# Four layer norms of the first and last tiles split over POOL, DVE and ACT in another way, in a two-layer kernel on one core

## The chip, the cores and the metric

The program runs on one core of a Trainium2 chip. The metric is the device time of one execution in microseconds (us). The core has five engines with queues of their own: PE (TensorE, matrix products and transposes into the PSUM banks), DVE (VectorE), ACT (ScalarE), POOL (GpSimd, which reads and writes SBUF alone) and SP (it issues the DMAs here). Each engine takes its instructions in the written order; engines wait for each other on semaphores.

## The reference

The input is x, 2 rows of 2048 tokens with 128 features in float32: 4096 tokens. Four sublayers follow, each with a residual and a layer norm over the 128 features:

```
x = norm(x + linear_attention(x))     # 16 heads of 8, causal, over 2048 tokens
x = norm(x + int8_linear(x))          # scale = max|x| over ALL tokens / 127
x = norm(x + lstm_like(x))            # gates f i o z; c = f*c + i*z along a row
x = norm(x + moe(x))                  # 8 experts of 176, top 2, and a shared one of 352
```

The int8 layer rounds x/scale to integers, multiplies by an integer weight and scales back. Because the scale is the maximum over all 4096 tokens, no tile of the second sublayer can begin before the attention of the last tile is normed. In the third sublayer the gates come from one product with x, the cell is a scan over a row's 2048 tokens, h = o * tanh(norm(c) * w + b).

## The kernel before

Work goes in 8 tiles of 512 tokens (4 chunks of 128), two tiles per buffer pair. It has three phases.

**Attention**, `attn_tile` on each engine, over 8 tiles of 4 chunks. Per chunk PE computes scores, DVE masks them, PE multiplies by the values, DVE divides (`normalise`), PE transposes and projects, DVE adds the residual and takes the statistics (`residual`). The norm of a tile is done a tile later: DVE's `attn_spread` aggregates the four chunks, POOL's `attn_rstd` computes 1/std and the shift, ACT's `attn_norm` applies them, DVE's `largest` takes the maximum. For the last tile these four steps follow behind the last chunk, all four chunks at once. Then DVE, PE and DVE form the scale over all partitions.

**The ramp**, `ramp` (L230), the same written-out order on all engines: the quantised product, the LSTM and the router of tile 0 and the beginning of tile 1 and 2. Steps are numbered; `first(n)` is step n of `recur` for tile 0, `second(n)` for tile 1, `out(n)` step n of `emit` for tile 0, `rounded(t, n)` a step of `quantise`. Within it tile 0 passes from engine to engine: transposed x to xs (DVE, L1193), xqT (POOL, L886), product (PE, L1544), y_ffn (DVE, L1147 and L1152), norm 0, transpose (PE), x2T_hi and x2T (ACT, L575 and L578), x2T_lo (DVE, L1160), gates f, i, z, o (PE, three products each, with a tanh on ACT), cell (DVE scan), norm 1, tanh, h and y_lstm (DVE), norm 2, transpose, router and MoE.

**The MoE loop**, `moe_tile`, 14 hidden blocks per tile: up-products on PE, silu on ACT, products on DVE (L1285, L1289), hid_hi on ACT (L651), the rest hid_lo on POOL (`block_low`, L901), down-product on PE. Steps of the LSTM of later tiles stand between the blocks. After the last tile come its transposed output, y_moe, norm 3 and the store on SP.

Each of the norms 0 to 3 runs the same way before: DVE's `layer_stats` (L1133) writes four statistics and four aggregates mv; POOL's `norm_std` (L849) computes var_eps, minus, the power rstd (L858, exponent -0.5) and shift; ACT's `layer_norm` (L558) applies scale and shift, one instruction for each chunk of 128 tokens. POOL's queue in the ramp has, behind norm 0 of tile 0, x1_b of tile 1 (L867, x1 plus bias, 128x512) and xqT of tile 1; behind norm 1 of tile 0, xqT of tile 2; behind the attention's last norm, x1_b of tile 0.

The power and what follows it, as written before:

```
nc.gpsimd.tensor_tensor(rstd[k][:], var_eps[k][:], minus_half[:], ALU.pow).then_inc(rs_r[k], 1)
pool.wait_ge(rs_r[k], 2 * t + 1)
settled(pool)
nc.gpsimd.tensor_tensor(shift[k][:], minus[k][:], rstd[k][:], ALU.mult).then_inc(rs_r[k], 1)
```

`settled(eng)` is a no-operation between a wait and the instruction that it holds back.

## Time and profile before

| what | value |
|---|---|
| median of 3 runs | 561.88 us (561.49 to 562.46) |
| the profiled execution's own time | 562.67 us |
| its span, first to last instruction | 560.8 us, 11304 instructions |
| PE busy | 488.9 us (87%) |
| PE weight loads busy | 398.6 us (71%) |
| DVE busy | 398.5 us (71%) |
| ACT busy | 350.4 us (62%) |
| POOL busy | 304.9 us (54%) |
| chain that ended last, by engine | PE 50%, ACT 14%, DVE 13%, POOL 10%, issue 10% |

The page also cuts the span into 40 slices; PE's tenths are `4689999999999335779999999999999999999992`: the threes and the five are the ramp, from about 185 to 240 us. The granted clock of PE is a share of 2.4 GHz; 0.5 is 1.2 GHz. Busy shares are means over the whole span, so what an edit in the ramp is worth is read from the timeline there. Spans on POOL are rough. In the timeline a row merges instructions of one kind that follow each other (x4), and its second number then runs from the first one's start to the last one's end; the text in brackets is the idle time ahead and what ended it.

### The profile page before, as it was taken

The numbers are of one execution on the slowest core, as the hardware profiler recorded it, in microseconds if no ns is written. First come the engines' busy times: TensorE is split into PE (matmuls) and PEld (weight loads), VectorE is DVE, ScalarE is ACT, GpSimd is POOL, SyncE is SP. The second block draws the span as 40 slices with busy tenths as digits, with TensorE's granted clock in tenths as the row PEclk, the third lists the DMA queues.
The fourth block names the chain that finished last, engine by engine and source line by source line (L and its number), as shares of the span: only waits on it lengthen the run. The fifth ranks groups of instructions, "written<-read, shape, count | busy, mean of one in ns | idle before, by whom it ended". The sixth has DMA issues, their size and how long they took to land.

```text
span 560.8 us, 11304 instructions
## 1 busy us (share of the span) xinstructions
PE 488.9 (87%) x3468; PEld 398.6 (71%) x3468; DVE 398.5 (71%) x1109; ACT 350.4 (62%) x758; POOL 304.9 (54%) x417
## 2 busy tenths in 40 slices
PE   4689999999999335779999999999999999999992
PEld 3669999999999223557776767777777767777771
DVE  2456877787787444359678878978977887888571
ACT  3756877776783225445766666667657657756552
POOL 6741651552453223157576667677576676566562
PEclk9789999999999657589999999999999999999998
DMA  5610000000000000000000000000000000000001
GB/s 149 130 38 3 20 4 20 21 20 2 3 2 4 0 0 2 0 0 2 1 2 1 20 1 2 20 1 0 21 1 1 20 1 2 19 2 19 1 1 38
DMA packets 15057, 8.28 MB, mean 15 GB/s; under 512 B 1587, under 2 KB 14998, under 8 KB 14998
## 3 DMA queue, kind: packets, MB, share of 16 engines
q1 hardware_dynamic: 14998, 7.56, 5.1%
q8 instruction: 28, 0.46, 0.3%
q14 instruction: 31, 0.25, 0.2%
HBM read 5.46 MB, written 2.10 MB: 13 GB/s over the span
## 4 chain that ended last, share of the span: by engine, by line
PE 50%; ACT 14%; DVE 13%; POOL 10%; issue 10%; POOLq 1%; DMA 0%; SPq 0%; ACTq 0%; DVEq 0%
PE bank L1351 8%; PE bank L1353 7%; PE bank L1352 7%; PE bank L1347 7%; PE bank L1411 6%; PE bank L1429 5%; PE bank L1454 5%; POOL rstd L858 4%; ACT x L562 4%; POOL hid_lo L901 4%; ACT v_own L480 3%; PE bank L1423 2%; DVE cell L1174 2%; ACT hid_hi L651 2%; ACT c_norm L562 2%
## 5 line engine op out<-in xcount | busy, mean ns | idle before, releaser
L901 POOL TENSOR_TENSOR hid_lo<-hid,hid_hi 128x512 fp32r<-128x512 f32 (+1 forms) x112 | 144.9, 1294 | 101.2 <-ACT hid_hi L651 99.3
L1351 PE MATMUL bank<-x3T_hi,w_hi 128*128 128x512 f32 (+1 forms) x224 | 94.3, 421 | 0.0
L1353 PE MATMUL bank<-x3T_hi,w_lo 128*128 128x512 f32 (+1 forms) x224 | 89.8, 401 | 0.0
L1352 PE MATMUL bank<-x3T_lo,w_hi 128*128 128x512 f32 (+1 forms) x224 | 89.5, 400 | 0.0
L1285 DVE TENSOR_TENSOR gu<-bank,w_bc 128x512 f32<-128x512 f32 x88 | 60.7, 690 | 33.8 <-PE bank L1353 31.7
L1289 DVE TENSOR_TENSOR hid<-gu,bank 128x512 f32<-128x512 f32 x88 | 60.5, 688 | 20.4 <-ACT bank L640 17.9
L640 ACT ACTIVATE bank<-bank 128x512 f32<-128x512 f32 x88 | 51.8, 588 | 35.7 <-PE bank L1353 35.5
L651 ACT ACTIVATE hid_hi<-hid 128x512 fp32r<-128x512 f32 (+1 forms) x112 | 69.9, 624 | 5.0 <-DVE hid L1293 4.3
L1411 PE MATMUL bank<-q_quad,k_heads 128*128 128x256 f32 (+1 forms) x256 | 54.5, 337 | 1.8 <-POOL k_heads L778 1.8
L1006 DVE TENSOR_TENSOR scores<-bank,causal_half 128x384 f32<-128x384 f32 x64 | 35.5, 556 | 24.0 <-PE bank L1411 22.1
L1411 PEld LDWEIGHTS bank<-q_quad,k_heads 128*128 128x128 f32 x256 | 45.7, 195 | 7.0 <-issue 2.2
L1353 PEld LDWEIGHTS bank<-x3T_hi,w_lo 128*128 128x128 f32 (+1 forms) x224 | 42.2, 188 | 10.4
L1352 PEld LDWEIGHTS bank<-x3T_lo,w_hi 128*128 128x128 f32 (+1 forms) x224 | 42.7, 190 | 7.8
L1351 PEld LDWEIGHTS bank<-x3T_hi,w_hi 128*128 128x128 f32 (+1 forms) x224 | 42.3, 189 | 7.7
L1351 PE MATMUL bank<-hid_hi,w_hi 128*128 128x512 f32 (+1 forms) x112 | 45.3, 405 | 2.1 <-POOL hid_lo L901 2.1
L1353 PE MATMUL bank<-hid_hi,w_lo 128*128 128x512 f32 (+1 forms) x112 | 44.2, 394 | 0.0
L1352 PE MATMUL bank<-hid_lo,w_hi 128*128 128x512 f32 (+1 forms) x112 | 44.0, 393 | 0.0
L480 ACT ACTIVATE v_own<-v_tok 32x128 f32<-32x128 f32 x128 | 40.5, 316 | 3.0
L858 POOL TENSOR_TENSOR rstd<-var_eps,minus_half 128x4 f32<-128x4 f32 x32 | 35.0, 1094 | 4.8
L1454 PE MATMUL bank<-scores,v_own 128*36 128x64 f32 (+1 forms) x1024 | 31.3, 213 | 1.8 <-ACT v_own L480 1.8
L786 POOL TENSOR_SCALAR a_var<-a_mv 128x4 f32<-128x4 f32 x8 | 1.6, 195 | 57.6 <-DVE a_mv L1060 57.6
L1454 PEld LDWEIGHTS bank<-scores,v_own 128*36 128x36 f32 x1024 | 27.1, 117 | 7.2 <-ACT v_own L480 2.7
(190 smaller groups left out, 1092.6 us busy)
## 6 DMA issues: line engine op xcount, KB each, us to landing
x_cur<-in_L_attn_x_dram SPq DMA_DIRECT2D x8, 256.0 KB, 2.8
out_dram<-x SPq DMA_DIRECT2D x8, 256.0 KB, 2.2
w_ff<-in_L_ffn_W_dram SPq DMA_DIRECT2D x2, 704.0 KB, 6.0
w_ff<-in_L_ffn_W_dram SPq DMA_DIRECT2D x8, 88.0 KB, 5.1
w_ff<-in_L_ffn_Ws_dram SPq DMA_DIRECT2D x2, 176.0 KB, 6.6
w_nat<-in_L_attn_W_dram SPq DMA_DIRECT2D x1, 256.0 KB, 3.3
w_raw<-in_L_ffn_weight_int_dram SPq DMA_DIRECT2D x1, 128.0 KB, 3.8
w_ff<-in_L_ffn_Ws_dram SPq DMA_DIRECT2D x1, 128.0 KB, 4.8
```

Source lines behind the costliest of these rows:

```text
L480: nc.scalar.activation(v_own[p][32 * r:32 * r + 32, :, QUADS * b:QUADS * (b + 1), r, 0:D], v_tok[p][32 * b:32 * b + 32, :, r::4, 0:D], ACT ...
L640: nc.scalar.activation(ps_g[j % 3][:], ps_g[j % 3][:], ACT.Silu).then_inc(s["silu_ready"], 1)
L651: nc.scalar.activation(hid_hi[b][0:m], hid[b][0:m], ACT.Copy).then_inc(s["hi_ready"], 1)
L858: nc.gpsimd.tensor_tensor(rstd[k][:], var_eps[k][:], minus_half[:], ALU.pow).then_inc(rs_r[k], 1)
L901: nc.gpsimd.tensor_tensor(hid_lo[b][0:m], hid[b][0:m], hid_hi[b][0:m].bitcast(F32), ALU.subtract)\
L1285: nc.vector.tensor_tensor(gu[j % 2][:], ps_u[j % 2][:], w_bc[p][:], ALU.mult)\
L1289: nc.vector.tensor_tensor(hid[b][:], gu[j % 2][:], ps_g[j % 3][:], ALU.mult)\
L1351: nc.tensor.matmul(o, w1, x_hi, start=first, stop=False)
L1352: nc.tensor.matmul(o, w1, x_lo, start=False, stop=False)
L1353: return nc.tensor.matmul(o, w0, x_hi, start=False, stop=last)
L1411: ins = nc.tensor.matmul(ps_scores[h][:, at:at + QUADS * size], k_heads[p][:, 4 * n + b, :, :].rearrange("p r j -> p (r j)"), q_quad[p][:, ...
L1454: ins = nc.tensor.matmul(ps_numT[rows, end - size:end], v_own[p][:, n, QUADS * b + g, :, :].rearrange("p r d -> p (r d)"), scores[h][:, at ...
```

## The change

Tile 0's norms 0, 1 and 2 and the last tile's norm 3 are split anew: DVE computes var_eps (`norm_var`), POOL only the power, DVE the shift and the four multiply-adds (`norm`); for norm 3, chunks 2 and 3 are DVE's and 0 and 1 stay with ACT. The other tiles' norms stay as they are. `norm_at_once(k, t)` says which are meant. In `ramp`, `out(0)` (the cell norm) moves ahead of `second(12, 13)`.

The attention's last tile is normed chunk by chunk: behind each chunk's statistics DVE aggregates and adds eps (`last_norm`), POOL raises one column to the power -0.5, and DVE later computes shift, x1 and the chunk's maximum (`last_largest`). ACT's and POOL's steps for that tile go.

xqT of tile 0 goes from POOL to DVE, as does hid_lo of the very last block (`last_low`). For tile 0, x2T_lo no longer waits for x2T's copy; the copy waits for x2T_lo. The f gate of tile 0 gets another PSUM bank for it. The no-operations ahead of the aggregates of `layer_stats` go. The buffer of the causal mask's source is shared with the scores.

```diff
+        def norm_at_once(k, t):
+            return t == (NT - 1 if k == 3 else 0)
...
             if t == 0:
-                return {15: pb[6], 17: pb[0], 19: pb[1], 21: pb[2]}[step]
+                return {15: pb[4], 17: pb[0], 19: pb[1], 21: pb[2]}[step]
...
             rounded(2, 9)
+            out(0)
             second(12, 13)
-            out(0, 3, 4)
+            out(3, 4)
...
             chunk_turned(NC - 1)
-            attn_norm(NT - 1, 1, 0)
-            attn_norm(NT - 1, 1, 1)
...
                     nc.scalar.activation(x2T_hi[:], ps_a[:], ACT.Copy).then_inc(s["x2hi_ready"], 1)
...
+                    if t == 0:
+                        act.wait_ge(s["x2lo_ready"], 1)
                     nc.scalar.activation(x2T[p][:], ps_a[:], ACT.Copy).then_inc(s["x2T_ready"], 1)
...
+                if norm_at_once(3, t):
+                    if half:
+                        return
+                    act.wait_ge(rs_r[3], 2 * t + 2)
+                    for n in (0, 1):
+                        nc.scalar.activation(x4[:, n, :], y_moe[:, n, :], ACT.Identity, bias=shift[3][:, n:n + 1],
+                                             scale=rstd[3][:, n:n + 1]).then_inc(nm_r[3], 1)
+                    return
...
-            attn_rstd(NT - 1)
+            for n in range(SUB):
+                pool.wait_ge(s["last_var"], n + 1)
+                nc.gpsimd.tensor_tensor(last_rstd[:, n:n + 1], last_var[:, n:n + 1], minus_half[:, 0:1], ALU.pow)\
+                  .then_inc(s["last_rstd"], 1)
...
             def norm_std(k, t, eps):
+                if norm_at_once(k, t):
+                    pool.wait_ge(ve_r[k], 2 * t + 1)
+                    nc.gpsimd.tensor_tensor(rstd[k][:], var_eps[k][:], minus_half[:], ALU.pow).then_inc(rs_r[k], 1)
+                    return
...
-                if step == 9:
+                if step == 9 and t:
                     pool.wait_ge(s["xs_ready"], t + 1)
...
+                if n == NJ * NT - 1:
+                    return
                 pool.wait_ge(s["hi_ready"], n + 1)
...
+            def last_norm(n):
+                c = NC - SUB + n
+                dve.wait_ge(s["astats_ready"], c + 1)
+                nc.vector.bn_aggr(last_mv[:, n, :], a_stats[:, n, :]).then_inc(s["last_mv"], 1)
+                dve.wait_ge(s["last_mv"], n + 1)
+                nc.vector.tensor_scalar(last_var[:, n:n + 1], last_mv[:, n, 1:2], LN_EPS, None, ALU.add)\
+                  .then_inc(s["last_var"], 1)
+
+            def last_largest(n):
+                c = NC - SUB + n
+                y = y_attn[(NT - 1) % 2][:, n, :]
+                dve.wait_ge(s["last_rstd"], n + 1)
+                nc.vector.scalar_tensor_tensor(last_shift[:, n:n + 1], last_mv[:, n, 0:1], -1.0, last_rstd[:, n:n + 1],
+                                               ALU.mult, ALU.mult).then_inc(s["last_shift"], 1)
+                dve.wait_ge(s["last_shift"], n + 1)
+                nc.vector.tensor_scalar(x1_all[:, c, :], y, last_rstd[:, n:n + 1], last_shift[:, n:n + 1],
+                                        ALU.mult, ALU.add).then_inc(s["last_x1"], 1)
+                dve.wait_ge(s["last_x1"], n + 1)
+                nc.vector.tensor_reduce(amax[:, NT - 1 + n:NT + n], x1_all[:, c, :], AX.X, ALU.max,
+                                        apply_absolute_value=True).then_inc(s["amax_ready"], 1)
...
+                    if t == NT - 1 and n > 1:
+                        last_largest(n - 2)
                     if n > 0:
                         residual(t, p, n - 1)
+                        if t == NT - 1:
+                            last_norm(n - 1)
...
             residual(NT - 1, 1, SUB - 1)
-            attn_spread(NT - 1)
-            largest(NT - 1)
...
+            last_largest(SUB - 2)
+            last_norm(SUB - 1)
+            last_largest(SUB - 1)
...
                     dve.wait_ge(st_r[k], SUB * t + n + 1)
-                    dve.wait_ge(ve_r[k], 2 * t)
-                    settled(dve)
+                    dve.wait_ge(rs_r[k], 2 * t)
                     nc.vector.bn_aggr(mv[k][:, n, :], stats[k][:, n, :]).then_inc(mv_r[k], 1)
+
+            def norm_var(k, t, eps):
+                dve.wait_ge(mv_r[k], SUB * (t + 1))
+                dve.wait_ge(nm_r[k], SUB * t)
+                nc.vector.tensor_scalar(var_eps[k][:], mv[k][:, :, 1], eps, None, ALU.add).then_inc(ve_r[k], 1)
+
+            def norm(k, t, dst, src, subs=range(SUB)):
+                dve.wait_ge(rs_r[k], 2 * t + 1)
+                nc.vector.scalar_tensor_tensor(shift[k][:], mv[k][:, :, 0], -1.0, rstd[k][:], ALU.mult, ALU.mult)\
+                  .then_inc(rs_r[k], 1)
+                dve.wait_ge(rs_r[k], 2 * t + 2)
+                for n in subs:
+                    nc.vector.tensor_scalar(dst(n), src(n), rstd[k][:, n:n + 1], shift[k][:, n:n + 1],
+                                            ALU.mult, ALU.add).then_inc(nm_r[k], 1)
...
                     dve.wait_ge(s["x2hi_ready"], t + 1)
-                    dve.wait_ge(s["x2T_ready"], t + 1)
+                    if t:
+                        dve.wait_ge(s["x2T_ready"], t + 1)
...
+                elif step == 9 and t == 0:
+                    dve.wait_ge(s["xs_ready"], 1)
+                    nc.vector.tensor_scalar(xqT[:], xs[:], -MAGIC, None, ALU.add).then_inc(s["xqT_ready"], 1)
...
+            def last_low():
...
+                dve.wait_ge(s["hi_ready"], n + 1)
+                dve.wait_ge(s["lo_ready"], n)
+                nc.vector.tensor_tensor(hid_lo[b][0:m], hid[b][0:m], hid_hi[b][0:m].bitcast(F32), ALU.subtract)\
+                  .then_inc(s["lo_ready"], 1)
```

## Rows read from the trace of the kernel before

**Rows 1.** Stages: us, busy us (instructions) of PE, PEld, DVE, ACT, POOL; PEclk.

```profile
189.00:214.00 25.00, 10.06 (x33) 6.95 (x33) 10.47 (x36) 6.97 (x14) 9.63 (x17) 0.50 0.00 0
...
214.00:236.00 22.00, 12.41 (x41) 8.71 (x42) 9.11 (x26) 10.82 (x22) 4.37 (x10) 0.65 0.01 1
...
249.00:540.00 291.00, 277.12 (x1307) 214.96 (x1308) 235.04 (x593) 192.99 (x383) 193.10 (x223) 1.00 0.02 7
```

**Rows 2.** Timeline, DVE and POOL in a later tile: start us, us, instruction.

```profile
320.04 0.18 DVE L1253 TENSOR_TENSOR in_order<-at_least,rev_index 128x32 f32<-128x32 f32 x1
...
320.19 1.29 POOL L901 TENSOR_TENSOR hid_lo<-hid,hid_hi 128x512 fp32r<-128x512 f32 x1 [1.47 <-ACT hid_hi L651]
...
320.25 1.27 DVE L1255 SCALAR_TENSOR_TENSOR score_e<-above,in_order 128x32 f32<-128x32 f32 x1
```

**Rows 3.** All instructions of line 966: ns min/median/max, first and last start.

```profile
L966 DVE TENSOR_SCALAR exp_q<-exp_q x8: 416/416/2060, 12.1 to 157.5; 128x512 f32<-128x512 f32 x8
```

**Rows 4.** Timeline, last attention tile up to the maximum over tokens.

```profile
183.17 0.29 DVE L1039 TENSOR_TENSOR attn<-bank,rden 128x128 f32<-128x128 f32 x1
...
184.15 0.27 ACT L498 ACTIVATE attnT<-bank 128x128 f32<-128x128 f32 x1
...
185.54 0.67 DVE L1065 TENSOR_REDUCE amax<-x_all 128x1 f32<-128x512 f32 x1
...
188.63 0.29 DVE L1049 TENSOR_TENSOR y_attn<-bank,x_bo 128x128 f32<-128x128 f32 x1 [1.73 <-PE bank L1474]
...
190.44 1.02 POOL L792 TENSOR_TENSOR a_rstd<-a_var,minus_half 128x4 f32<-128x4 f32 x1
...
194.31 0.16 DVE L1117 TENSOR_REDUCE amax<-amax 128x1 f32<-128x8 f32 x1
```

**Rows 5.** Timeline, tile 0 quantised.

```profile
195.99 0.75 DVE L1193 TENSOR_SCALAR xs<-bank,inv_scale 128x512 f32<-128x512 f32 x1
...
196.93 0.62 POOL L886 TENSOR_SCALAR xqT<-xs 128x512 bf16<-128x512 f32 x1 [3.91 <-DVE xs L1193]
```

**Rows 6.** Timeline, tile 0's first norm and the split of its transpose.

```profile
199.71 0.87 DVE L1136 BATCH_NORM_STATS2 stats<-y_ffn 128x6 f32<-128x128 f32 x4
...
200.49 0.40 DVE L1141 BATCH_NORM_AGGREGATE mv<-stats 128x2 f32<-128x6 f32 x4
...
203.00 1.26 POOL L867 TENSOR_TENSOR x_b<-x_all,rows_bc 128x512 f32<-128x512 f32 x1
...
204.23 0.62 POOL L886 TENSOR_SCALAR xqT<-xs 128x512 bf16<-128x512 f32 x1
...
204.87 1.11 PE L1347 MATMUL bank<-ident,x 128*128 128x128 f32 x4 [5.80 <-ACT x L562]
...
206.02 0.60 ACT L575 ACTIVATE x2T_hi<-bank 128x512 fp32r<-128x512 f32 x1 [1.21 <-PE bank L1347]
...
207.19 0.69 DVE L1160 TENSOR_TENSOR x2T_lo<-bank,x2T_hi 128x512 fp32r<-128x512 f32 x1 [5.60 <-ACT x2T L578]
```

**Rows 7.** Timeline, tile 0, cell and LSTM norm: last aggregate, first transpose.

```profile
216.54 0.40 DVE L1141 BATCH_NORM_AGGREGATE mv<-stats 128x2 f32<-128x6 f32 x4
...
220.63 1.09 PE L1347 MATMUL bank<-ident,c_norm 128*128 128x128 f32 x4 [4.07 <-ACT c_norm L562]
...
226.00 0.40 DVE L1141 BATCH_NORM_AGGREGATE mv<-stats 128x2 f32<-128x6 f32 x4
...
230.15 1.11 PE L1347 MATMUL bank<-ident,x 128*128 128x128 f32 x4 [1.23 <-ACT x L562]
```

**Rows 8.** Timeline, the end of the kernel.

```profile
547.31 2.57 POOL L901 TENSOR_TENSOR hid_lo<-hid,hid_hi 128x512 fp32r<-128x512 f32 x2 [0.94 <-ACT hid_hi L651]
...
550.02 0.47 PE L1351 MATMUL bank<-hid_hi,w_hi 128*128 128x512 f32 x1 [0.37 <-POOL hid_lo L901]
...
553.85 0.40 DVE L1141 BATCH_NORM_AGGREGATE mv<-stats 128x2 f32<-128x6 f32 x4
...
556.51 1.65 ACT L562 ACTIVATE x<-y_moe,shift,rstd 128x128 f32<-128x128 f32 x4 [4.92 <-POOL shift L861]
```

More of the change, by code:

```diff
@@ L71, in build_program @@
         SCORES = QUADS * (HALF + 32)
-        causal = sb("causal", [P, HALF])
         causal_half = sb("causal_half", [P, SCORES])
@@ L94, in build_program @@
         w_lo = sb("w_lo", [P, W_COLS], F32R)
-        amax = sb("amax", [P, NT])
+        amax = sb("amax", [P, NT - 1 + SUB])
         amax1 = sb("amax1", [P, 1])
@@ L132, in build_program @@
         scores = [sb1(f"scores{h}", [P, SCORES]) for h in range(2)]
+        causal = scores[0][:, 0:HALF]
         state = sb1("state", [P, 3, QUADS, 64])
@@ L146, in build_program @@
         a_shift = sb1("a_shift", [P, SUB])
+        last_mv = sb1("last_mv", [P, SUB, 2])
+        last_var = sb1("last_var", [P, SUB])
+        last_rstd = sb1("last_rstd", [P, SUB])
+        last_shift = sb1("last_shift", [P, SUB])
         first.close()
@@ L575, in recur @@
                     nc.scalar.activation(x2T_hi[:], ps_a[:], ACT.Copy).then_inc(s["x2hi_ready"], 1)
-                    if not (isinstance(t, int) and t < 2):
+                    if t >= 2:
                         act.wait_ge(s["ylstm_ready"], t - 1)
+                    if t == 0:
+                        act.wait_ge(s["x2lo_ready"], 1)
                     nc.scalar.activation(x2T[p][:], ps_a[:], ACT.Copy).then_inc(s["x2T_ready"], 1)
@@ L602, in emit @@
                 if step == 0:
+                    if norm_at_once(1, t):
+                        return
                     act.wait_ge(s["cnT_ps"], t)
@@ L712, in _ @@
             nc.gpsimd.memset(ident[:], 0.0).then_inc(s["z_set"], 1)
-            nc.gpsimd.memset(causal[:], 1.0).then_inc(s["z_set"], 1)
+            nc.gpsimd.memset(causal, 1.0).then_inc(s["z_set"], 1)
             nc.gpsimd.memset(head_of[:], 1.0).then_inc(s["z_set"], 1)
@@ L896, in block_low @@
                 m = units(j)
+                if n == NJ * NT - 1:
+                    return
                 pool.wait_ge(s["hi_ready"], n + 1)
@@ L1155, in recur @@
                     layer_stats(0, t, lambda n: y_ffn[:, n, :])
+                    if norm_at_once(0, t):
+                        norm_var(0, t, LN_EPS)
+                elif step == 9 and norm_at_once(0, t):
+                    norm(0, t, lambda n: x2[p][:, n, :], lambda n: y_ffn[:, n, :])
                 elif step == 13:
                     dve.wait_ge(s["x2hi_ready"], t + 1)
-                    dve.wait_ge(s["x2T_ready"], t + 1)
+                    if t:
+                        dve.wait_ge(s["x2T_ready"], t + 1)
                     dve.wait_ge(s["o_ps"], t)
@@ L1186, in recur @@
                     layer_stats(1, t, lambda n: ps_cell[:, P * n:P * n + P])
+                    if norm_at_once(1, t):
+                        norm_var(1, t, 4 * LN_EPS)
             def quantise(t, step):
@@ L1194, in quantise @@
                       .then_inc(s["xs_ready"], 1)
+                elif step == 9 and t == 0:
+                    dve.wait_ge(s["xs_ready"], 1)
+                    nc.vector.tensor_scalar(xqT[:], xs[:], -MAGIC, None, ALU.add).then_inc(s["xqT_ready"], 1)
             def emit(t, p, step):
-                if step == 7:
+                if step == 0 and norm_at_once(1, t):
+                    norm(1, t, lambda n: c_norm[:, n, :], lambda n: ps_cell[:, P * n:P * n + P])
+                elif step == 7:
                     dve.wait_ge(s["tc_ready"], t + 1)
@@ L1209, in emit @@
                     layer_stats(2, t, lambda n: ps_b[:, P * n:P * n + P])
+                    if norm_at_once(2, t):
+                        norm_var(2, t, LN_EPS)
+                elif step == 13 and norm_at_once(2, t):
+                    norm(2, t, lambda n: x3[p][:, n, :], lambda n: ps_b[:, P * n:P * n + P])
                 elif step == 17:
@@ L1294, in block_product @@
                       .then_inc(s["hid_ready"], 1)
+            def last_low():
+                n = NJ * NT - 1
+                m = units(NJ - 1)
+                b = (2 * NJ - 1) % 4
+                dve.wait_ge(s["hi_ready"], n + 1)
+                dve.wait_ge(s["lo_ready"], n)
+                nc.vector.tensor_tensor(hid_lo[b][0:m], hid[b][0:m], hid_hi[b][0:m].bitcast(F32), ALU.subtract)\
+                  .then_inc(s["lo_ready"], 1)
             def finish(t, p):
@@ L1304, in finish_stats @@
                 layer_stats(3, t, lambda n: y_moe[:, n, :])
+                if norm_at_once(3, t):
+                    dve.wait_ge(s["out_stored"], 16 * t)
+                    norm_var(3, t, LN_EPS)
+                    norm(3, t, lambda n: x4[:, n, :], lambda n: y_moe[:, n, :], subs=(2, 3))
             def moe_tile(t, p, k, last=False):
@@ L1339, in _ @@
             moe_tile(NT - 1, 1, None, last=True)
+            last_low()
             finish(NT - 1, 1)
```

9 lines of the change are left out of this document (7 added, 2 removed).

## The prediction, made before the changed kernel had run

> **What bounds the kernel now.** I read the page first (engine shares, the slices, the chain that ended last), then the busy time by stage, then the timeline of the three stretches that the diff touches. From 249 to 540 us TensorE is busy 277 of 291 us at the full clock [rows 1]: there it is the bound, and nothing in this change shortens its work. Between the last attention chunk and the first full MoE tile it is not: from 189 to 214 us PE has work for 10 us of 25, DVE and POOL about as much, so one dependent chain runs from engine to engine [rows 1]. The same holds behind the last matmul. Time taken off these two chains moves the end one for one. The profiled execution took 562.67 us for a span of 560.8; the median of the runs is 561.88, 0.79 less. I sum against the former and subtract the result from the latter.
>
> **A port lock that decides several terms.** score_e, 32 columns, starts 0.06 after a POOL subtraction and lasts 1.27 instead of about 0.18 (the operation ahead of it, same size); it ends at 321.52, 0.04 after POOL's 321.48 [rows 2]. exp_q, one input and one output in SBUF, takes 0.416 and once 2.06 [rows 3]. So a DVE instruction with two SBUF inputs, or a copy-like one inside SBUF, waits for the whole POOL instruction that is under way. The change puts such DVE instructions directly behind POOL's power, where POOL has a large instruction queued. The Trainium skill (SBUF — State Buffer, "SBUF: two separate sides") calls this an exclusive lock held by whichever starts first, and gives the release as the other's end plus about 115 ns. The trace agrees on the lock and shows 0.04 for the release; by the page's figure three hand-overs would cost some 0.2 more, an estimate, and the time would be 557.5.
>
> **A. Last attention tile, norm per chunk.** Common prices: a one-column DVE instruction 0.16, as the last small reduction [rows 4], plus 0.03 to a dependent one; a reduction of 128 columns 0.29 (0.67 for 512 in rows 4, less 0.16, a quarter of it, plus 0.16); a 128-column multiply-add in SBUF 0.25 (0.416 for 512 [rows 3] is its upper end, 0.16 its lower). So last_largest costs DVE 0.2 + 0.28 + 0.2 (the next independent instruction starts before the reduction ends) = 0.68, and last_norm 0.42. POOL's power on one column isn't in the trace: between 0.20 (a plain 4-column operation, as POOL's other small steps) and 1.02 (four columns [rows 4]); I take 0.41, a quarter of the difference on top of 0.20.
> Added on the path: in the iteration of chunk 62 both stand ahead of normalise(62), 1.10 later. attn ended at 183.46 and attnT on ACT began at 184.15 [rows 4]; with 0.3 for the transpose between, 0.4 was slack, by ACT's row nearer 0.3: 0.8 is late. last_norm of the next chunk then delays the reduction at 185.54 and with it normalise(63) by 0.4. Sum +1.2. Chunk 61 only gets last_norm, which fits into DVE's wait for the next scores; if it didn't, 0.4 more.
> Removed: from y_attn at 188.63 to the small reduction at 194.31 are 5.68 [rows 4]. After: 0.33 addition, 0.21 statistics, 0.68 last_largest(2), 0.36 aggregate and add, 0.19 to POOL (DVE xs end 196.74, POOL 196.93 [rows 5]), 0.41 power = 2.18. Then x1_b of tile 0, queued on POOL behind the power, takes the port for 1.26 (as its sister [rows 6]) and holds DVE's shift: 3.50; then 0.28 multiply-add and 0.32 reduction: 4.10. 1.58 saved, less 1.2: **0.4** gained. Ends: -0.25 with a power of 1.02, +1.4 if DVE gets the port first.
>
> **B. xqT of tile 0 on DVE.** POOL ended 0.81 after xs (196.74 to 197.55 [rows 5]); on DVE 0.03 + 0.42 (the price of exp_q): **0.36** gained. POOL is idle then. Bounds 0.1 (0.70 as any one-per-cycle instruction of 512) and 0.5.
>
> **C. First norm of tile 0, and x2T_lo.** From the end of mv (200.89) to PE at 204.87 are 3.98 [rows 6]. After: add on DVE 0.20, 0.18 to POOL, power 1.02: +1.40. Now POOL goes on with x1_b(1), 1.26, and xqT(1), 0.62, that stood behind its shift before [rows 6]. DVE's shift gets in between them, but the multiply-adds wait for it, so xqT(1) is ahead: +1.40 + 1.26 + 0.04 + 0.62 = +3.32, then four multiply-adds, 0.81 to 0.87 (as four statistics of the same width [rows 6]; 0.42 as one exp_q is the lower end, 1.65 as ACT's four the upper) = +4.1 to +4.2. **0.15 lost**; +1.3 if DVE is first. The Trainium skill (VectorE: DVE Perf Modes, "The TRN2 errata") prices an SBUF instruction at 58 cycles plus a half per column here, 0.127 us, four 0.51, an estimate: C would gain 0.2 and the time be 556.9; no run here shows this instruction.
> x2T_lo waited for x2T's copy, 207.19, though x2T_hi ended at 206.62 [rows 6]; with 0.09 for the semaphore it starts at 206.71: **0.48** gained. The copy moves behind it on ACT, covered by the f gate's three matmuls, which write a bank of their own now: 1.28 for 3 x 512 columns at 1.2 GHz, an estimate, against 0.60 for a copy of that size (x2T_hi). Without that cover it would cost 0.6.
>
> **D. Cell norm.** mv end 216.94 to PE 220.63: 3.69 [rows 7]. After: +1.40 to the power's end, POOL's xqT(2) 0.62 ahead of the shift: +2.06; four multiply-adds from PSUM, which need no shared port: 0.95 (xs, 512 columns in one, takes 0.75 [rows 5]; ACT's four 1.65 [rows 8]; nearer to the first) = +3.05: **0.6** gained (bounds -0.1, +1.0). The step is moved ahead of x2T_lo(1) on DVE, which would begin 2.1 later than before; its reader, the f gate of tile 1, stands behind the cell transposes on PE, (+3.1 to +3.8 if four transposes take 0.7, an estimate), and finds x2T_lo ready at +3.8; what it is later is lost from D.
>
> **E. LSTM norm.** 226.40 to 230.15: 3.75 [rows 7]. No large POOL instruction is queued behind this power: +1.40, shift 0.25, four from PSUM 0.95, 0.05: 2.65. **1.1** gained (bounds 0.4, 1.4). PE has tile 1's z gate ahead of the transposes; I put its end just before that, and if it ends later, E is less.
>
> **F. The end.** The last hid_lo on POOL starts 1.29 after the one before (two in 2.57 from 547.31) and PE follows at 550.02 [rows 8]; on DVE it starts when that one has ended, at about 548.70, and takes about 0.70 (one element per cycle, as the 0.67 of the 512-column reduction in rows 4): 549.4 and 0.05 to PE. PE's matmuls of the block before must have ended too, so I take **0.5** (0.2 to 0.57). Last norm: mv end 554.25 to ACT's fourth at 558.16 is 3.91 [rows 8]; after: +1.40, shift 0.25, two on ACT 0.88 beside two on DVE: 2.6: **1.3** gained. The store behind is the same.
>
> Edits without a price: no-operations taken out ahead of bn_aggr and amax with 11 columns (below 0.05 each, beside waiting); minus dropped on POOL (in E and F counted); causal in scores[0] (set up before its first use).
>
> Sum: 0.4 + 0.36 - 0.15 + 0.48 + 0.6 + 1.1 + 0.5 + 1.3 = 4.6. 562.67 becomes 558.1 in the profiled execution; against the median **557.3**.
>
> **Rivals.** *The lock doesn't bite* (DVE first at each hand-over, or POOL's queued instruction comes late): A 1.0, C 1.45 and D 0.4 more: 554.5. For it: both engines are released by the same power. Against: POOL needs no semaphore to go on, DVE does, and xqT follows x_b without a gap (204.26, 204.23 [rows 6]).
> *Heavier prices*: a one-column power at 1.02 (-0.6) and PSUM multiply-adds at ACT's price in D and E (-1.4): 2.6 gained, 559.3. For it: neither is in the trace. Against: xs does 512 columns in 0.75.
> *The clock*: the granted clock is 0.50 (1.2 GHz) from 189 to 214, 0.65 on the mean from 214 to 236, and 1.00 from 249 [rows 1]; so part of the second stretch ran at 2.4 GHz, and the full clock came for good when PE had no gaps any more, in the first MoE blocks. Those start earlier now. If the rise comes later than it did, PE does half as much for that long in a stretch where it is the bound: 0.5 us lost for each us. From 9 us later on the gain is gone, from 11.4 on the kernel is slower, by 0.2% at least: 563 and above. For it: the gaps in the ramp change. Against: less idle time can as well bring it forward.
>
> **How the numbers follow.** Forecast 0.55, with 556.3 to 558.3 as its own range (single clock steps and the ends of B, E and F); lock not biting 0.18; heavier prices 0.21; clock 0.06, two thirds of it slower. About 0.2% (1.1 us: 560.8 and 563.0) is what a measurement of this kernel can tell from no change. Within it lie a third of the clock case and a quarter of the heavier one: 0.07. Slower 0.04, faster 0.89. The range from 554.0 to 560.2 takes in the first three cases but for their outer ends.
>
> **What would show it.** x_b directly behind the last one-column power and behind tile 0's first power, with a DVE shift stretched over it; y_attn of the last chunk 1.2 later relative to the scores; x2T_lo starting before x2T's copy; 2.65 from mv to PE in the LSTM norm; 2.6 behind the last mv. Wrong it would be if the one-column power takes 1 us, if the shifts aren't stretched, or if the stretch at 0.50 clock gets longer by what the chains get shorter.

## The result, and the profile after

The changed kernel takes **559.41 us** (median of 10 runs, 558.07 to 560.79) against 561.63 (10 runs) for the kernel before on the same chip: ratio 0.9962, 95% interval 0.9949 to 0.9975. That is 2.2 us faster, inside the outer range of the forecast (554.0 to 560.2) but outside the 556.3 to 558.3 that the sum gave for itself, and less than half of the 4.6 us that it had promised. Run once more beside the first experiments it took 558.76 (558.24 for the profiled execution) against 561.80: 0.9944 (0.9925 to 0.9964), 3.0 us.

The profiled execution took 560.35 us for a span of 558.5; the gain over the profiled execution before is 2.32. Between fixed instructions in both traces (start to start, but the last row, which runs from the end of the last aggregate to the end of ACT's last multiply-add) it falls apart as follows. "Other" holds code that no step touches.

| stretch | step | before | after | gain | forecast |
|---|---|---|---|---|---|
| last mask to the small maximum over tokens | A | 12.62 | 12.57 | 0.05 | 0.4 |
| small maximum to q8 of tile 0 | B | 3.30 | 2.96 | 0.34 | 0.36 |
| q8 to x2T's transposes, tile 0 | C | 7.26 | 7.28 | -0.02 | -0.15 |
| those to the f gate | x2T_lo | 3.07 | 2.65 | 0.42 | 0.48 |
| cell transposes to c_norm's | D | 5.60 | 5.23 | 0.37 | 0.6 |
| y_lstm's transposes to x3's | E | 6.11 | 5.27 | 0.84 | 1.1 |
| last hid to y_moe | F | 5.65 | 6.37 | -0.72 | 0.5 |
| last aggregate to the last multiply-add | last norm | 3.91 | 2.52 | 1.39 | 1.3 |
| other, by difference in the spans | none | | | -0.4 | 0 |

Two rows stand out: A, which gives nothing, and F, which has the wrong sign.

The busy time by stage (stretch, its length, busy us and instructions of PE, PEld, DVE, ACT and POOL, granted clock), which answers to [rows 1]:

```profile
189.00:214.00 25.00, 11.19 (x36) 7.66 (x36) 15.68 (x48) 4.21 (x8) 7.38 (x10) 0.52 0.00 0
214.00:236.00 22.00, 13.60 (x46) 9.71 (x46) 12.94 (x39) 8.52 (x15) 3.23 (x4) 0.63 0.00 1
249.00:540.00 291.00, 277.11 (x1308) 215.18 (x1307) 232.80 (x593) 193.05 (x383) 193.23 (x222) 1.00 0.02 7
```

DVE is busy 5 and 4 us longer in the first two stretches, ACT and POOL less: the work went where it was sent. Of the 5, some 2.4 are no work: they are the time for which DVE instructions are held by POOL, as the next rows show. Nobody is busy all the time there, as before.

The timeline of the changed kernel, the last chunk and the small maximum (start us, us, instruction), answers to [rows 4]:

```profile
190.81 0.29 DVE L1082 TENSOR_TENSOR y_attn<-bank,x_bo 128x128 f32<-128x128 f32 x1 [1.73 <-PE bank L1578]
...
191.53 0.35 DVE L1111 TENSOR_SCALAR x_all<-y_attn,last_rstd,last_shift 128x128 f32<-128x128 f32 x1
...
192.55 0.54 POOL L871 TENSOR_TENSOR last_rstd<-last_var,minus_half 128x1 f32<-128x1 f32 x1 [4.16 <-DVE last_var L1101]
...
193.06 1.26 POOL L898 TENSOR_TENSOR x_b<-x_all,rows_bc 128x512 f32<-128x512 f32 x1
...
193.13 1.21 DVE L1108 SCALAR_TENSOR_TENSOR last_shift<-last_mv,last_rstd 128x1 f32<-128x1 f32 x1 [0.66 <-POOL last_rstd L871]
...
195.07 0.16 DVE L1177 TENSOR_REDUCE amax<-amax 128x1 f32<-128x11 f32 x1
```

What to see: POOL goes from the power straight into x_b, the one-column shift on DVE begins 0.07 later and ends at 194.34, with x_b's 194.32. That is the lock of the forecast, in its place and at its price. The power on one column takes 0.54 and the 128-column multiply-add 0.35.

Tile 0's first norm and x2T_lo, beside [rows 6]:

```profile
201.56 1.02 POOL L879 TENSOR_TENSOR rstd<-var_eps,minus_half 128x4 f32<-128x4 f32 x1 [7.24 <-DVE var_eps L1205]
...
202.55 1.26 POOL L898 TENSOR_TENSOR x_b<-x_all,rows_bc 128x512 f32<-128x512 f32 x1
...
202.62 1.21 DVE L1209 SCALAR_TENSOR_TENSOR shift<-mv,rstd 128x4 f32<-128x4 f32 x1 [0.44 <-POOL rstd L879]
...
203.78 0.62 POOL L917 TENSOR_SCALAR xqT<-xs 128x512 bf16<-128x512 f32 x1
...
203.87 1.38 DVE L1213 TENSOR_SCALAR x<-y_ffn,rstd,shift 128x128 f32<-128x128 f32 x4
...
207.21 0.69 DVE L1238 TENSOR_TENSOR x2T_lo<-bank,x2T_hi 128x512 fp32r<-128x512 f32 x1 [1.96 <-ACT x2T_hi L585]
```

The shift is held a second time, and the four multiply-adds, begun 0.09 behind xqT of tile 1, take 1.38. All instructions of that line in this stretch (ns min/median/max of one):

```profile
L1213 DVE TENSOR_SCALAR x<-y_ffn,rstd,shift x4: 334/337/614, 203.9 to 204.9; 128x128 f32<-128x128 f32 x4
```

One of the four takes 614, the others 334 to 337: the first is held until xqT is done (203.87 + 0.61 = 204.48; xqT ends at 204.40).

The cell and the LSTM norm, beside [rows 7]:

```profile
218.19 0.62 POOL L917 TENSOR_SCALAR xqT<-xs 128x512 bf16<-128x512 f32 x1
...
218.25 0.57 DVE L1209 SCALAR_TENSOR_TENSOR shift<-mv,rstd 128x4 f32<-128x4 f32 x1 [0.43 <-POOL rstd L879]
218.85 1.37 DVE L1213 TENSOR_SCALAR c_norm<-bank,rstd,shift 128x128 f32<-128x128 f32 x4
...
227.36 0.16 DVE L1209 SCALAR_TENSOR_TENSOR shift<-mv,rstd 128x4 f32<-128x4 f32 x1 [1.12 <-POOL rstd L879]
227.56 1.37 DVE L1213 TENSOR_SCALAR x<-bank,rstd,shift 128x128 f32<-128x128 f32 x4
```

The shift of the cell norm is held by xqT of tile 2 (to 218.82), that of the LSTM norm is free at 0.16. Out of PSUM four multiply-adds take 1.37 in both.

The end, beside [rows 8]:

```profile
546.97 0.69 DVE L1392 TENSOR_TENSOR hid_lo<-hid,hid_hi 128x512 fp32r<-128x512 f32 x1 [1.30 <-POOL hid_lo L934]
547.01 0.47 PE L1455 MATMUL bank<-hid_hi,w_hi 128*128 128x512 f32 x1 [1.26 <-POOL hid_lo L934]
...
547.61 0.63 PE L1457 MATMUL bank<-hid_hi,w_lo 128*128 128x512 f32 x1
548.03 0.63 PE L1455 MATMUL bank<-hid_hi,w_hi 128*128 128x512 f32 x1
...
553.57 1.01 POOL L879 TENSOR_TENSOR rstd<-var_eps,minus_half 128x4 f32<-128x4 f32 x1 [6.71 <-DVE var_eps L1205]
...
554.87 0.88 ACT L681 ACTIVATE x<-y_moe,shift,rstd 128x128 f32<-128x128 f32 x2 [4.72 <-DVE shift L1209]
```

hid_lo ends at 547.66, but the last product only begins at 548.03, behind the one before: 0.63 for a matmul of 512 columns instead of the 0.40 of full clock. The clock fell to half during these products. Busy time of TensorE over the last 3 us ahead of y_moe (stretch, its length, PE busy, granted clock), first of the kernel before, then of the changed one:

```profile
549.34:552.34 3.00, 1.91 (x9) 1.00 0.15 43
```

```profile
548.35:551.35 3.00, 2.28 (x7) 0.50 0.00 0
```

In the kernel before the last products ran at 2.4 GHz, in this execution of the changed one at 1.2.

### The profile page after: what moved, and what is told of

Same layout as the page of the kernel before. It is cut to its first block, busy times and chain, and to the rows that moved or that the text cites. A ratio compares the mean times of both kernels' runs of the same rounds, so it can differ in the third digit from the quotient of the medians.

```text
span 558.5 us, 11291 instructions
## 1 busy us (share of the span) xinstructions
PE 490.5 (88%) x3468; PEld 400.4 (72%) x3468; DVE 408.4 (73%) x1148; ACT 343.4 (61%) x740; POOL 301.1 (54%) x403
## 4 chain that ended last, share of the span: by engine, by line
PE 48%; ACT 13%; issue 13%; DVE 12%; POOL 11%; POOLq 1%; DMA 0%; SPq 0%; ACTq 0%; DVEq 0%
PE bank L1455 7%; PE bank L1457 7%; PE bank L1451 7%; PE bank L1456 7%; PE bank L1515 6%; POOL hid_lo L934 5%; PE bank L1533 5%; PE bank L1558 4%; POOL rstd L889 3%; ACT x L570 3%; ACT v_own L490 2%; ACT hid_hi L667 2%; PE bank L1527 2%; DVE cell L1252 2%; PE bank L1485 2%
## 5 line engine op out<-in xcount | busy, mean ns | idle before, releaser
L889 POOL TENSOR_TENSOR rstd<-var_eps,minus_half 128x4 f32<-128x4 f32 x28 | 30.9, 1105 | 4.1
L766 POOL TENSOR_TENSOR xT_lo<-xT,xT_hi 128x512 fp32r<-128x512 f32 x8 | 10.2, 1273 | 33.2 <-ACT xT_hi L448 33.2
```

## The experiments

Single runs differ by several microseconds, so the verdicts rest on stretches between fixed instructions, and medians are given beside them. "Changed" is the changed kernel.

**1. The changed kernel once more.** No edit.

> The changed kernel once more, for a second profile. Theory 1 (the half clock in the last 11 us of the first profile, 0.42 us per 512-column product from 547.3 on, is a matter of where the chip happens to look, as is the 0.8 us later start of the last attention chunk): another execution can have the full clock there; time 558 to 561 in two groups, median 559.4, and with the full clock the stretch from the last but one hid_lo to y_moe is about 1.2 shorter than in the first profile. Theory 2 (the changed order itself makes the clock fall earlier): the half clock from 547 on again, in each profile of a kernel with this tail.

Measured: 558.76; profiled 558.24. In this execution the clock rose for good near 234 us, not 240 as in the first (2.06 less from the first MoE product to the cell transposes of tile 1), and fell again ahead of the last products (6.56 from the last hid to y_moe). A, B, C, x2T_lo, E and the last norm repeat within 0.01; D's stretch was 5.60, as long as before the change, with the cell's transposes at half clock (1.04 for four; they ran at full clock in the first execution, 0.66, as before the change). One more profile with the fall doesn't decide between the two theories.

**2. The last attention tile normed as before.**

```diff
-                            last_norm(n - 1)
...
-            last_largest(SUB - 2)
-            last_norm(SUB - 1)
-            last_largest(SUB - 1)
+            attn_spread(NT - 1)
+            largest(NT - 1)
```

> The changed kernel with the attention's last tile normed at once as before (ACT, POOL's a_rstd, one maximum); all else changed. Theory 1 (what the chunked norm saves behind the last chunk, 1.4, it costs ahead of it in DVE's queue, 1.4): same as the changed kernel, 559.4, within 0.3. Rival (the forecast's term A, 0.4 gained): 559.8. Rival (the chunked norm is a loss): 559.0 or less.

Measured: 559.55 (12 runs), ratio to before 0.9959 (0.9940 to 0.9979). The three parts of A go back to 4.91, 2.02 and 5.69: 12.62, against 12.57. Chunk by chunk costs 1.37 ahead of the last attn and saves 1.42 behind y_attn. The edit nets nothing on the path; the medians (559.55 against 558.76, their intervals overlapping) don't tell it from 0 either. In this execution the last products ran at full clock, with the same tail as in the changed kernel. So, against the second theory of experiment 1, that tail doesn't bring the fall on every time:

```profile
545.30:548.30 3.00, 2.28 (x10) 1.00 0.29 87
```

From the last hid to y_moe it was 5.15: the 0.5 of step F, where the clock stays.

**3. x1_b ahead of the powers.** POOL's two large additions are issued before the powers instead of behind them.

```diff
-            first(2, 3, 5, 7)
+            first(2, 3, 5)
             second(0)
+            first(7)
```

(and x1_b of tile 0 stands ahead of POOL's loop over last_var).

> The changed kernel with two POOL instructions moved ahead of the powers they stood behind: x1_b of tile 0 ahead of the last attention tile's powers, x1_b of tile 1 ahead of tile 0's first power. Theory 1 (port lock): the shift behind the last one-column power takes 0.15 instead of 1.21, tile 0's first shift at most 0.6 (xqT of tile 1 is still there): 1.7 less, 557.7. Rival (the 1.21 is not the lock, or what is gained there is lost to the next wait): both shifts as long as before, or the chain no shorter, 559.4.

Measured: 556.02, ratio 0.9890 (0.9864 to 0.9915). From y_attn to the small maximum 3.22 (1.04 less), from q8 to x2T 6.40 (0.88 less). The timeline of this kernel:

```profile
192.36 0.16 DVE L1113 SCALAR_TENSOR_TENSOR last_shift<-last_mv,last_rstd 128x1 f32<-128x1 f32 x1 [0.66 <-POOL last_rstd L874]
...
200.79 0.62 POOL L922 TENSOR_SCALAR xqT<-xs 128x512 bf16<-128x512 f32 x1
...
200.84 0.57 DVE L1214 SCALAR_TENSOR_TENSOR shift<-mv,rstd 128x4 f32<-128x4 f32 x1 [0.48 <-POOL rstd L882]
201.45 1.11 DVE L1218 TENSOR_SCALAR x<-y_ffn,rstd,shift 128x128 f32<-128x128 f32 x4
```

The shift that had taken 1.21 takes 0.16 with nothing behind POOL's power. In the first norm xqT now holds the shift and the multiply-adds are free: four in 1.11. So the lock is what ate C's and most of A's gain, and with it out of the way both steps pay. The two stretches give 1.92 together; the median is 2.7 below that of experiment 1, further than the theory's 1.7, and that surplus isn't assigned.

**4. TensorE kept busy in the tail.** Seven matmuls of 512 columns, whose results nobody reads, in the two gaps ahead of the last but two and the last but one of the down-products.

```diff
+                if n in (NJ * NT - 3, NJ * NT - 2):
+                    pe.wait_ge(s["wT_ready"], NT)
+                    for _ in range((2, 5)[n - (NJ * NT - 3)]):
+                        nc.tensor.matmul(ps_b[:], w_hi[:, 0:P], x3T_hi[p][:], start=True, stop=True)
```

> The changed kernel with seven products of 512 columns more on PE, written to a bank that nobody reads, in the two gaps ahead of the last but one and the last but two down-product. Theory 1 (the clock falls because of these gaps, and costs 1.0 in executions in which it falls before the last product): granted clock 1.00 to the end of the products, no time above 559.5, median 558.5. Rival (the half clock in the tail has another cause, or its cost is hidden): the two groups as before, median 559.4; fillers that delay the products would add up to 1.

Measured: 558.07, ratio 0.9928 (0.9903 to 0.9953); 0.7 below the changed kernel on the same chip, the intervals overlapping. Two of the six runs, 559.53 and 559.64, lie above the 559.5 that the theory allowed. The profiled execution kept the full clock, and the stretch is 5.17 instead of 6.37 and 6.56:

```profile
544.56:547.56 3.00, 2.28 (x10) 1.00 0.28 87
```

**5. The last attention tile's steps behind normalise.** last_norm and last_largest fall into DVE's wait. Behind the last chunk its last_norm now stands ahead of last_largest of the third chunk.

```diff
                     if c > 0:
                         normalise(c - 1)
+                    if t == NT - 1 and n > 1:
+                        last_norm(n - 2)
+                        if n > 2:
+                            last_largest(n - 3)
```

(and they are taken out where they stood, ahead of it).

> The changed kernel with one thing moved: last_norm and last_largest of the earlier chunks of the last attention tile stand behind normalise of the chunk before instead of ahead of it, so that they fall into DVE's idle time. Theory (prices: term A gave nothing because the per-chunk steps cost 1.37 on the path before they save 1.42 behind it): the stretch from the last mask to the last attn falls from 6.29 us back to 4.92, the stretch from y_attn to amax1 falls from 4.26 to about 3.6, since last_largest(2) is no longer ahead of the last power; the span is 2.0 shorter (1.4 at least) and the median about 557.3. Rival (the clock hands it back: what the chain saves is lost where TensorE runs at half clock): the two stretches may shorten, but the median stays within 0.6 of the changed kernel's 559.3.

Measured: 556.47, ratio 0.9882 (0.9851 to 0.9913), 0.8 below the price theory's figure and far from the rival's. The stretches are 4.91, 1.57 and 3.63: 10.11 against 12.57. The first and the third are the edit's, 1.37 and 0.63. The middle one, 1.57 instead of 2.02, is the clock's: in this execution it fell only at 189.6 us, so that TensorE's output projection still ran at full clock. In experiment 7, with the same order, it fell at 186.8 and the stretch is 2.02 again; in the kernel before with step F alone it fell at 189.2 and the stretch is 1.57. The whole of the 1.37 was DVE's order, not work:

```profile
187.91 0.29 DVE L1072 TENSOR_TENSOR attn<-bank,rden 128x128 f32<-128x128 f32 x1
188.12 0.17 DVE L1099 BATCH_NORM_AGGREGATE last_mv<-a_stats 128x2 f32<-128x6 f32 x1
...
188.97 0.29 DVE L1114 TENSOR_REDUCE amax<-x_all 128x1 f32<-128x128 f32 x1
189.48 0.29 DVE L1082 TENSOR_TENSOR y_attn<-bank,x_bo 128x128 f32<-128x128 f32 x1 [0.23 <-PE bank L1580]
```

Aggregate, shift, multiply-add and reduction stand between attn and y_attn, and DVE still waits 0.23 for TensorE behind them.

**6. Tile 0's first norm shared by ACT and DVE.**

```diff
                     if norm_at_once(0, t):
+                        if step == 9:
+                            layer_norm(0, t, 0, lambda n: x2[p][:, n, :], lambda n: y_ffn[:, n, :])
                         return
```

(DVE's loop takes `subs=(2, 3)`.)

> The changed kernel with tile 0's first norm shared: chunks 0 and 1 are multiplied and shifted on ACT, chunks 2 and 3 on DVE (all four on DVE in the changed kernel, 1.38 us). Theory (prices: a DVE multiply-add of 128 columns with two per-row operands takes 0.34 to 0.35, not the 0.2 forecast): two on DVE take 0.70, two on ACT 0.88 beside them, x2T of tile 0 begins 0.5 earlier, and the median is 0.5 below 559.3. Rival (POOL's xqT of tile 1, beside the four, stretches them through the port): the two left on DVE take 0.9 or more and x2T is less than 0.3 earlier.

Measured: 559.45 (0.9939, 0.9916 to 0.9962), no different from the 559.3 of the changed kernel; x2T begins 0.43 earlier. The two multiply-adds left on DVE take 0.86, between the 0.70 of the theory and the 0.9 of the rival, and one line shows why:

```profile
L1215 DVE TENSOR_SCALAR x<-y_ffn,rstd,shift x2: 334/474/615, 203.1 to 203.6; 128x128 f32<-128x128 f32 x2
```

One is again 615 and one 334. The theory had taken 0.34 for the price of each; the free four of the third experiment (1.11) and the next one (two in 0.60) say 0.34 for the first and 0.26 for every further one, and that xqT's lock adds 0.28 to the first. So the rival's mechanism was there, at a smaller price.

**7. Four edits together:** x1_b first, xqT of tiles 0 to 2 on DVE, the steps behind normalise, the first norm shared.

```diff
-                if step == 9 and t:
+                if step == 9 and not (isinstance(t, int) and t < 3):
```

> The changed kernel with four edits together: x1_b of tiles 0 and 1 ahead of the powers on POOL, xqT of tiles 0 to 2 on DVE, the last attention tile's steps behind normalise as above, and tile 0's first norm shared between ACT and DVE. Theory (prices and the lock): the terms are worked out from the marks of the single runs: 1.37 on the path to attn, 1.2 from y_attn to amax1 or a little more, 0.88 and 0.5 at x2T of tile 0, up to 0.5 at the cell norm, where xqT of tile 2 no longer stands ahead of the shift: 4.5 less than the changed kernel, a median of 554.8. Rival (the clock hands it back): half of it or less, 557 and above.

Measured: 554.47, ratio 0.9841 (0.9809 to 0.9873); the theory had said 554.8, the rival 557 and above. The stretches: 4.91 to attn, 2.60 from y_attn to the maximum, 5.90 to x2T, 4.92 for the cell norm. All instructions of DVE's multiply-add there, with nothing of POOL beside them:

```profile
L1222 DVE TENSOR_SCALAR c_norm<-bank,rstd,shift x4: 402/402/409, 213.1 to 214.1; 128x128 f32<-128x128 f32 x4
L1222 DVE TENSOR_SCALAR x<-y_ffn,rstd,shift x2: 340/344/347, 199.0 to 199.2; 128x128 f32<-128x128 f32 x2
```

From PSUM one takes 0.40 (four 1.37, so 0.32 for each further one), from SBUF 0.34.

**8. TensorE kept busy in the ramp.** 57 matmuls that nobody reads.

```diff
+            def busy(b, times):
+                for _ in range(times):
+                    nc.tensor.matmul(pb[b][:], w_hi[:, 0:P], w_hi[:, 0:512], start=True, stop=True)
```

> The changed kernel with 57 matmuls of 512 columns added on TensorE, whose results nobody reads, where it waits between the last attention chunk and the first MoE tile: 6 before amaxT, 4 before q8 of tile 0, 16 before x2T, 3 before the f gate, 7 before cellT, 11 before cnT, 4 before the y_lstm transposes, 2 before x3T, 4 before the o gate of tile 1. Theory of the clock (the granted clock is half in this stretch because TensorE has gaps in it): the granted clock is 1.00 from about 200 us on instead of from 234 or 240 on; every product and transpose in the stretch takes half as long, the first full MoE block begins 5 to 7 us earlier, and the median is about 553.5. Rival (the gaps don't decide, or the clock falls anyhow): the clock stays at half, the added matmuls take 0.43 each and delay x2T of tile 0 by about 1.1; 559.3 to 560.5.

Measured: 555.83, ratio 0.9867 (0.9832 to 0.9903): 3.5 below the changed kernel's 559.3, the mean of its 18 runs. Busy time of TensorE, changed kernel first:

```profile
189.00:212.00 23.00, 9.91 (x34) 0.50 0.00 0
214.00:219.00 5.00, 1.53 (x12) 1.00 0.01 2
221.00:239.00 18.00, 14.35 (x41) 0.50 0.00 1
```

```profile
196.00:204.00 8.00, 4.52 (x24) 1.00 0.01 2
205.00:208.00 3.00, 3.00 (x11) 0.50 0.00 0
209.00:225.00 16.00, 12.50 (x60) 1.00 0.00 1
226.00:228.00 2.00, 2.00 (x8) 0.50 0.00 0
230.00:242.00 12.00, 8.09 (x46) 1.00 0.00 0
```

The clock is full through most of the ramp; it falls where a gap was left open (TensorE idle for 2.5 us ahead of 204.3, and for 1.2 ahead of 225.6), and once more from 242.6 to 246.0, in the first MoE blocks, behind gaps of 1.9 and 2.1 that hold no added matmuls. The theory's 553.5 was 2.3 too low; it had assumed no such falls. The rival (half clock throughout) is out.

**9. to 11. Why the tail ran at half clock.** Step F undone in the changed kernel (the edit below), step F alone in the kernel before (the same lines the other way round), and the kernel before once more.

```diff
-                if n == NJ * NT - 1:
-                    return
...
-            last_low()
```

> The changed kernel with the last hid_lo back on POOL (step F undone, all else as changed). What is to be told apart: why TensorE runs the last products at half clock in the changed kernel. Theory (the gaps ahead of the last products, which this edit doesn't touch, and where in the execution they fall): half clock is seen here as in the changed kernel; from the last hid to y_moe it is 6.4 plus 0.5, some 6.9, where the clock has fallen and 5.65 where not; runs with a mean granted clock of 0.938 are as frequent as there (8 of 18), and the median is 0.3 to 0.6 above 559. Rival (the last hid_lo on DVE brings the fall on): the stretch is 5.65 at full clock, no run is at 0.938, and the median is 0.5 or more below 559.

> The kernel before with one step of the change alone: the last hid_lo on DVE. Theory (position, not this step): the clock stays at 1.00 through the last products as in the kernel before, the stretch from the last hid to y_moe falls from 5.65 to 5.15 us and the median is 0.5 below the kernel before's. Rival (the step brings the fall on): the stretch rises to 6.4, the mean clock falls by 0.003 or so from 0.943, and the median is 0.7 above.

> The kernel before once more, for a second profile of it. Both theories: mask of the last chunk about 181.7, 7.1 from the f gate to cellT, 5.65 from the last hid to y_moe with the clock at 1.00 through the last products. If the clock falls ahead of the last products here, the tail of the kernel before isn't always at full clock either, and the position in the execution decides.

The same 3 us ahead of y_moe, in this order:

```profile
548.85:551.85 3.00, 2.27 (x7) 0.50 0.00 0
```

```profile
547.96:550.96 3.00, 2.28 (x10) 1.00 0.29 87
```

```profile
549.20:552.20 3.00, 1.92 (x9) 1.00 0.14 43
```

With F undone the clock falls all the same (stretch 6.79, as forecast). Its median, 558.71, isn't the 0.3 to 0.6 above 559 of the theory, and 4 of its 12 runs have a mean clock of 0.938, where the changed kernel had 8 of 18. That mark doesn't tell of the tail: experiment 1's profile, at 0.941, has the fall too. What goes with 0.938 is the late rise, at 240 us in both profiles that have it. With F alone it stays (5.14, 0.51 less than before, as forecast; median 560.91 against 561.10, ratio 1.0009, 0.9990 to 1.0028, so 0.5 isn't told from nothing by the median). The rival, that step F brings the fall on, is out: the step is neither needed for it nor enough.

Over all profiles: of nine that have the change's norms and no added matmuls in the tail (changed, again, 2, 3, 5 to 9) eight show half clock in these 3 us and one, the second experiment, full; the three of the kernel before (twice, and with step F alone) all show full. In the eight the granted clock falls 2.3 to 2.6 us behind the start of the last hid, in the other four 8.5 to 8.7 behind it, when the last products are done. The sequence of TensorE's products up to the gaps is the same in all twelve, and with the gaps filled (experiments 4 and 12) the clock stayed up both times. What sets the moment isn't shown. It is not how late in the execution the tail comes: the last hid starts at 542.79 us in experiment 1 and at 543.91 in experiment 6, where the clock falls, and at 543.15 in the second, where it stays. That only kernels with the change's norms show the fall may be chance or not; three profiles without them can't tell.

**12. The four edits with TensorE kept busy:** 68 added matmuls in the ramp and up to the first MoE blocks (the expectation says 65), 7 in the tail.

> The four edits together (x1_b first, xqT on DVE, the last attention tile's steps behind normalise, the first norm shared) with added matmuls whose results nobody reads in TensorE's gaps: 65 between the last attention chunk and the first MoE block, and 7 in the two gaps ahead of the last two products. Theory of the clock: the gain of the edits (median 554.5 without the added ones) and that of the clock (3.5 in the median of the kernel with added matmuls alone, 1.2 in the tail) add up: 550 to 551. Rival (the added matmuls stand in the way now that the chain is shorter): x2T of tile 0 or cellT begins later than in the four edits without them, and the median is 553 to 555.

Measured: **547.04** (545.90 to 548.93), ratio 0.9751 (0.9727 to 0.9775), 14 us faster than the kernel before and 3 to 4 below the forecast. Beside the four edits alone (experiment 7) the profile is 4.8 us shorter up to the first MoE product, where experiment 8 had gained 3.6 on the changed kernel's first profile, 2.7 from there to the last hid (1.0 there), and 1.3 behind it. The falls of experiment 8 are gone, and one row shows the ramp from 194 us on at full clock.

```profile
188.00:192.00 4.00, 3.10 (x10) 0.50 0.00 0
194.00:246.00 52.00, 44.99 (x223) 1.00 0.00 1
246.00:540.00 294.00, 276.53 (x1297) 1.00 0.02 7
```

From the f gate to the cell transposes it takes 5.24 instead of 7.09, and x2T and cellT come earlier than without the added matmuls (199.47 and 206.78 against 199.98 and 209.59), so they stand in nobody's way.

## Why the prediction missed, step by step

- **What bounds the kernel, and that these chains move the end one for one:** held, but for what the clock gives and takes. In the first profile the stretches up to the first MoE product sum to 2.0, and that product starts 2.0 earlier behind the last mask.
- **The lock:** held, in all three places ([rows 2, 3] in the kernel before; 1.21, 1.21 and 0.57 for the shifts after). Experiment 3 takes it away and gets 1.92 back. Of the release: held instructions ended 0.01 to 0.08 behind POOL's. The Trainium skill (SBUF — State Buffer, "A bandwidth-pool intuition that's wrong (but worth ruling out)") gives about 115 ns behind DVE's end, for POOL's side waiting on DVE. Here DVE waits on POOL, and no row is that late.
- **A, 0.4 forecast, 0.05 measured:** the step that failed is the size of the two sums, not their form. On the path the steps cost 1.37 instead of 1.2 and behind it they save 1.42 instead of 1.58. The 128-column multiply-add enters both (0.35, not 0.25), the one-column power the second alone (0.54, not 0.41). Each sum missed by no more than 0.17, but both to the same side, and the difference of two terms of about 1.4 was gone.
- **B, x2T_lo and the last norm:** 0.34, 0.42 and 1.39 against 0.36, 0.48 and 1.3: right to 0.1.
- **C, -0.15 forecast, -0.02 measured:** right in its order (x_b, xqT, then the multiply-adds, of which the first is held to xqT's end). From xqT's end to the end of the fourth it is 0.85 (204.40 to 205.25), where the forecast let four take 0.81 to 0.87. That is luck: four free ones take 1.11 (experiment 3), and the first one's time lies under xqT but for 0.08. By the Trainium skill (VectorE: DVE Perf Modes, "The TRN2 errata") four would be 0.51, an estimate. The free four take 1.11.
- **D and E, 0.6 and 1.1 forecast, 0.37 and 0.84 measured:** the mis-sized term is the four multiply-adds from PSUM, taken at 0.95 from xs, and measured at 1.37. It costs 0.42 in each; the power's end came 0.1 earlier than summed and gave some of it back. D also hangs on the clock: in experiment 1 it gained nothing. The rival of heavier prices had put 1.4 on these two terms, of which 0.84 came; its other part, a one-column power at 1.02, didn't come.
- **F, 0.5 forecast, -0.72 measured:** the step that failed is the silent assumption that TensorE's last products run at the clock of the profile before. The edit itself gave its 0.51 (experiment 10), and half clock took 1.2 away (6.37 against 5.15). The prediction priced the clock only for the ramp, as a late rise, and put its fall in the tail at nothing without a reason. Filling the gaps (experiment 4) brings the stretch back to 5.17; why it falls at that moment stays open.
- **The rival of the clock:** the late rise didn't come. It was at 240.3 us against 241.2 before, 7.4 and 7.2 behind the first MoE product. Within the changed kernel a rise 5.8 later costs 2.06 (first profile against experiment 1), 0.36 for each us and not the 0.5 of the forecast.
- **The sum.** With the clock as in the profile before the terms come to 0.05 + 0.34 - 0.02 + 0.42 + 0.37 + 0.84 + 0.51 + 1.39 = 3.9. So 0.7 of the missing 2.3 was prices, and the rest is clock and chance: 1.2 in the tail, and 0.4 net in code that no step touches. Of that, the last mask is 0.8 later. In all fourteen profiles this goes with an early stretch at half clock: the mask comes at 181.2 to 181.8 us where that stretch ends at 35.9 to 37.9, and at 182.5 to 183.0 where it ends at 38.9 to 39.4, in the kernel before with step F alone too; so it isn't the change's. The MoE tiles are 0.5 shorter, a difference that most kernels with the change show in part and that isn't assigned. In the medians 2.2 and 3.0 of 3.9 arrived. The tail's half clock, weighted by how often the profiles show it, would account for 1.1 of the gap; what is left lies within the intervals.
- **The number.** The median, 559.4, is the 559.3 of the rival of heavier prices by luck: that rival took 2.0 off for prices, of which 0.7 came, and the clock in the tail made up for most of the rest.

The form of the forecast (one chain, the lock, the order of the steps) stood up; two prices, one difference of large terms, and one assumption on the clock didn't.

## What to carry to other kernels

Ahead of a small DVE instruction on the critical path look at what POOL has queued behind the instruction that releases it: issuing the large one first was worth 1.9 us here, more than any step of the change. Put work that fills an engine's waiting time behind the instruction that others wait for, not ahead of it (2.0 us). And where a chain leaves TensorE idle, sum the time at both clocks, or fill the gaps: the same edits are worth 7.6 us against the kernel before without the added matmuls and 14 with them.

## What the hardware showed that had not been expected

- A DVE instruction held by POOL doesn't add its own time behind POOL's end: the shift that takes 0.16 ended 0.02 behind x_b, and the first multiply-add, 0.34 when free, ended 0.08 behind xqT. (POOL's ends in a profile are rough.)
- A multiply-add of 128 x 128 with two per-row operands takes 0.34 from SBUF and 0.40 from PSUM, and 0.26 and 0.32 for each that follows: dearer per column than xqT's 0.43 for 512 columns. POOL's power takes 0.54 to 0.62 for one column and 1.02 for four.
- Matmuls that nobody reads, put into TensorE's gaps, change its granted clock: from 0.50 to 1.00 over the ramp (experiments 8 and 12), and they kept it at 1.00 through the last products (experiments 4 and 12). Without them the clock fell ahead of the last products in eight of nine profiles of kernels with the change's norms and in none of three without, though TensorE's work there is the same. The Trainium skill (TensorE: Matmul & The Clock Gate, "What's actually happening") has the lower clock as the default that activity releases, and a monitor that doesn't start anew with the kernel, so that the place of a change varies. It does vary here: the rise comes at 234.5 us in one execution of the changed kernel and at 240.3 in another.
